# One decoder layer on one core: the router's work and weight splits of eleven experts placed among the cross attention

**Trace summary.** The page is one execution under the profiler, slowest core; times in us unless marked ns, Lnnn a source line. Parts: engine busy times, 40 slices in busy tenths (PEclk is TensorE's granted clock), DMA queues, the critical chain, the costliest instruction groups (busy, mean ns, idle before and its releaser), DMA issues.

```text
span 775.7 us, 14196 instructions
## 1 busy us (share of the span) xinstructions
PE 592.6 (76%) x4866; PEld 349.9 (45%) x4866; DVE 451.3 (58%) x846; ACT 389.8 (50%) x860; POOL 198.7 (26%) x330
## 2 busy tenths in 40 slices
PE   3668988998889888988997875877403999999910
PEld 1343433433243343333336664757403777777700
DVE  2466755857255767676223555656793555555558
ACT  1303545655545555565774546564413676766600
POOL 2310004010020000021531520301003576666532
PEclk9877999999899999999998997887555999999965
DMA  6560000006032000001555264206642122222263
GB/s 207 108 137 2 2 1 1 2 4 120 1 79 45 2 2 1 1 2 41 126 122 86 77 128 142 99 16 221 213 144 101 63 90 84 86 87 83 63 237 115
DMA packets 34112, 60.90 MB, mean 79 GB/s; under 512 B 4996, under 2 KB 23853, under 8 KB 33148
## 3 DMA queue, kind: packets, MB, share of 16 engines
q1 hardware_dynamic: 26144, 42.24, 21.0%
q0 software_dynamic: 4320, 11.80, 4.9%
q10 hardware_dynamic: 3580, 5.96, 2.2%
HBM read 43.21 MB, written 16.38 MB: 77 GB/s over the span
## 4 chain that ended last, share of the span: by engine, by line
PE 50%; DVE 21%; DMA 15%; issue 6%; POOL 3%; ACT 3%; SPq 1%; ACTq 1%; DVEq 0%; POOLq 0%
PE ps L1226 9%; PE ps L1265 8%; PE ps L1247 6%; DMA XN<-by_token,index 5%; DVE nmx L931 5%; PE ps L1378 5%; PE ps L1293 3%; DMA BIGBUF<-query_parts 3%; DVE nm L931 3%; PE ps L1391 3%; DVE BIGBUF L1132 3%; PE ps L1229 2%; DMA BIGBUF<-in_L_ffn_w_dram 2%; PE ps L1171 2%; PE ps L1250 2%
## 5 line engine op out<-in xcount | busy, mean ns | idle before, releaser
L754 ACT ACTIVATE ARENA<-ps 128x512 f32<-128x512 f32 (+1 forms) x264 | 150.9, 598 | 101.1 <-PE ps L1247 49.9
L931 DVE TENSOR_REDUCE nmx<-ps 128x2 f32<-128x1024 f32 (+3 forms) x108 | 126.1, 1182 | 69.8 <-PE ps L1229 36.6
L1226 PE MATMUL ps<-BIGBUF 96*128 96x512 bf16 (+3 forms) x384 | 103.8, 344 | 27.3 <-DVE nm L931 8.2
L931 DVE TENSOR_REDUCE nm<-ps 128x12 f32<-128x924 f32 (+4 forms) x76 | 73.9, 987 | 66.2 <-PE ps L1229 33.2
L1247 PE MATMUL ps<-BIGBUF 99*128 99x512 bf16 x288 | 104.9, 393 | 0.3 <-ACT ARENA L754 0.3
L1265 PE MATMUL ps<-ARENA,XN 128*32 128x512 f32 x432 | 78.8, 617 | 0.5 <-ACT ARENA L754 0.2
L624 POOL CAST MP<-nm 128x16 bf16<-128x16 f32 x32 | 8.1, 253 | 268.7 <-DVE scratch L940 144.6
L1378 PE MATMUL ps<-XN,BIGBUF 128*128 128x128 f16 x1080 | 70.4, 224 | 4.9 <-DVE XN L1089 2.9
L1226 PEld LDWEIGHTS ps<-BIGBUF 96*128 96x128 bf16 x384 | 36.9, 103 | 81.1 <-DVE nmx L931 21.5
L1378 PEld LDWEIGHTS ps<-XN,BIGBUF 128*128 x1080 | 66.1, 100 | 7.3 <-DVE XN L1089 3.5
L639 POOL DMA_INDIRECT by_choice<-XN,dest x45 | 52.2, 1160 | 41.1 <-DVE XN L1110 40.5
(11 more groups left out here) (222 smaller groups left out, 1056.3 us busy)
## 6 DMA issues: line engine op xcount, KB each, us to landing
XN<-in_L_ffn_w_dram SPq DMA_DIRECT2D x14, 512.0 KB, 5.5
query_parts<-BIGBUF SPq DMA_DIRECT2D x16, 384.0 KB, 2.5
BIGBUF<-query_parts SPq DMA_DIRECT2D x8, 768.0 KB, 7.8
BIGBUF<-query_parts SPq DMA_DIRECT2D x8, 512.0 KB, 10.0
STG<-in_L_ffn_w_dram SPq DMA_DIRECT2D x8, 512.0 KB, 4.6
BIGBUF<-in_L_ffn_w_dram SPq DMA_DIRECT2D x6, 512.0 KB, 5.7
X<-in_x_dram SPq DMA_DIRECT2D x4, 512.0 KB, 5.4
BIGBUF<-query_parts SPq DMA_DIRECT2D x8, 256.0 KB, 11.4
```

Of the source, the lines that this page charges most:

```text
L754: nc.scalar.activation(PRING[q % RING][0:rows], bank(q % RING_AT)[0:rows], ACT.Exp, scale=SCALE).then_inc(p_ready, 1)
L931: ins = nc.vector.tensor_reduce(dst.rearrange("p (a h) -> p a h", a=width), ps[:, ring_home[o]:ring_home[o] + width, 0:nh * ns].rearrange( ...
L1226: ins = mm(o_[:, a * ns:(a + 1) * ns], QT[0:KQ, c, h, col:col + P], keys, start=a == 0, stop=not diag and a == nh - 1, skip_group_check=True)
```

**Timings so far.**

- median of 3 runs: 776.82 us (774.55 to 777.37)
- the profiled execution's own time: 777.66 us
- its span in the profile: 775.7 us
- TensorE busy: 592.6 us (76%)
- VectorE busy: 451.3 us (58%)
- ScalarE busy: 389.8 us (50%)
- GpSimd busy: 198.7 us (26%)
- VectorE's share of the chain that ended last: 21%

**Computes.**

```python
x = x + attention(layernorm(x))                 # x: (2, 1024, 256), 16 heads of 16
x = x + cross_attention(layernorm(x), ctx)      # ctx: (2, 77, 256)
h = layernorm(x)                                # the experts' part from here, N = 2048 tokens
logits = h @ gate_w.T                           # 14 experts
probs = softmax(logits)
top2_p, top2_i = top_k(probs, 2)
w = top2_p / maximum(top2_p.sum(-1), 1e-10)
hh = gelu(einsum('nd,edf->nef', h, w1) + b1)    # w1: (14, 256, 512)
out = einsum('nef,efd->ned', hh, w2) + b2       # w2: (14, 512, 256)
x = x + clip(h + w[:, 0] * out[n, top2_i[:, 0]] + w[:, 1] * out[n, top2_i[:, 1]], -100, 100)
```

**Modification.**

- The router's work is cut by chunks. Normalization, transposes, logits, their maximum and exponential are entries of the list, 5.5 to 7.5 places behind the last tile of each chunk; softmax and choices run once for tiles 0 to 11 ("rs", among the last cross-attention tile's entries) and once for 12 to 15. The ranking matmuls are cut in the same way. GpSimd's router constants are made at the start of the cross-attention.
- The weights come through three staging buffers. Eleven experts are loaded and split from the start of the cross-attention on, in the order of ROUNDS; the last three (slots 6, 7, 9) around its last tiles, the last of them partly in the middle of the index computation.
- Buffers are laid out anew, so that staging and finished splits do not meet what is still in use; the router's small arrays move into a free part of XT.
- The comparison of rows is cut in four, each followed by its eight matmuls; the row indices are found before the tile table (TE), no longer after it. The weights of the two choices are normalized after the first `turn` of the expert stage, and the wait for the second bias stands at its third step.

```diff
@@ -45,10 +45,10 @@
     WPE = C * F
     assert LAT == P and WPE == FC * D and KQ <= 96 and HG * P == 512 and S <= SP
 
-    HIGH_AT = (0, 1, 2, 3, 11, 12, 14, 15)
-    MIDDLE = len(HIGH_AT) // 2
-    EARLY = 6
-    LATE = E - EARLY
+    ROUNDS = ((8, 0), (11, 0), (10, 1), (0, 0), (1, 1), (12, 0), (13, 1), (2, 0), (3, 1), (4, 0), (5, 1), (6, 0), (7, 1), (9, 2))
+    ROUND_AT = ((0.3, 3.0), (4.7, 7.4), (6.7, 9.3), (9.0, 11.5), (11.0, 13.5), (13.2, 15.7), (15.2, 17.6), (17.3, 19.8),
+                (19.3, 21.8), (21.4, 24.3), (23.4, 26.2))
+    assert len(ROUNDS) == E
...
-        STG = [sb("STG", [P, 2 * WPE])[:], XN[:].rearrange("p n d -> p (n d)")]
+        STG = sb("STG", [P, 2 * WPE])
         RING = 8
-        PRING = [PR[:, a, u, :] for a in range(3) for u in range(2)] + [STG[0][:, u * 512:(u + 1) * 512] for u in range(2)]
-        KV2 = STG[0][0:S, 2 * 512:2 * 512 + B * 2 * D].rearrange("p (b d) -> p b d", b=B)
-        EARLY_STG = [STG[1], STAGE]
+        PRING = [PR[:, a, u, :] for a in range(3) for u in range(2)] + [STG[:, u * 512:(u + 1) * 512] for u in range(2)]
+        YF = STG[:, 2 * 512:4 * 512].rearrange("p (a t) -> p a t", a=2)
+        STAGES = [BIGBUF[:, 9 * 2 * WPE:10 * 2 * WPE], XN[:].rearrange("p n d -> p (n d)"), STG[:]]
...
             for n in range(NC):
-                put.append((done[number[("X", 4 * n + 3)]] + 6.2, ("pow", n + 2 * NC, 0)))
-            for k in range(EARLY):
-                free = max(tail[k % 2] + 1 + 4 * (k // 2), done[number[("X", 4 * (k // 2) + 3)]] + 1)
-                put += [(free + 0.03, ("load", k, 0))]
-                put += [(free + d + 0.04, (what, k, h)) for d, what, h in
-                        ((2, "high", 0), (2.5, "high", 1), (3, "low", 0), (3.5, "low", 1))]
+                put += [(done[number[("X", 4 * n + 3)]] + d, o) for d, o in (
+                    (5.5, ("pow", n + 2 * NC, 0)), (5.8, ("xn3", n, 0)), (6.2, ("rx", n, 0)), (6.6, ("rx", n, 1)),
+                    (6.7, ("xd", n, 0)), (7.3, ("rl", n, 0)), (7.35, ("lg", n, 0)), (7.5, ("ex", n, 0)))]
+            z = done[number[("S", N - 1)]]
+            put.append((z + 10.3, ("rc", 0, 0)))
+            for k, (at, high) in enumerate(ROUND_AT):
+                put += [(z + d, (what, k, h)) for d, what, h in
+                        ((at, "load", 0), (high, "high", 0), (high + 0.5, "high", 1), (high + 1, "low", 0), (high + 1.5, "low", 1))]
+            end = done[number[("X", N - 1)]]
+            put += [(z + 26.0, ("load", E - 3, 0)), (z + 27.8, ("load", E - 2, 0)), (end + 3.0, ("load", E - 1, 0)),
+                    (end + 0.5, ("high", E - 3, 0)), (end + 1.6, ("high", E - 3, 1)), (end + 2.2, ("high", E - 2, 0)),
+                    (end + 3.1, ("high", E - 2, 1)), (end + 7.6, ("high", E - 1, 0)), (end + 7.7, ("high", E - 1, 1)),
+                    (end + 1.0, ("rs", 0, 0)), (end + 1.5, ("low", E - 3, 0)), (end + 2.6, ("rs", 0, 1)),
+                    (end + 5.3, ("low", E - 3, 1)), (end + 6.0, ("low", E - 2, 0)), (end + 6.1, ("low", E - 2, 1))]
             put.sort(key=lambda o: o[0])
 
             out, moved, home, before, users, at = [], set(), {}, {}, [None] * RING_BANKS, 0
...
                 elif kind == "load":
...
+                    slot_, a = ROUNDS[n]
+                    if use(n) > 0:
+                        sp.wait_ge(raw_low[a], use(n))
+                    elif a == 0:
+
+                        sp.wait_ge(st_full, unit_at[(number[("S", N - 1)], 4 * quads(N - 1) - 1)] + 1)
+                    elif a == 1:
+                        sp.wait_ge(ring_full, full_at[("xt", 2 * NC - 1, 1)])
+                    else:
+                        sp.wait_ge(pv_done, len(quad_at))
+                        sp.wait_ge(yf_turned, 2 * N)
+                    sp.dma_start(STAGES[a][:, 0:WPE].rearrange("p (c f) -> p c f", c=C),
+                                 w1[slot_].rearrange("(c p) f -> p c f", p=P)).then_inc(raw_loaded[a], 16)
+                    sp.dma_start(STAGES[a][:, WPE:2 * WPE].rearrange("p (c f) -> p c f", c=FC),
...
+                elif kind == "rc":
+                    router_constants()
...
-            router_constants()
             pool.wait_ge(index_ready, 1)
             pool.wait_ge(x3_stored, 16 * 4)
-            pool.wait_ge(w["lo_ready"], CREDIT + LATE)
+            for a in range(3):
+                pool.wait_ge(raw_low[a], USES[a])
             AFTER = 5
...
+                elif kind == "rx":
+                    full(o)
+                    nc.scalar.copy(XT[:, :, k * 2 * P:(k + 1) * 2 * P],
+                                   slot_of(o).rearrange("p (c t) -> p c t", c=C)).then_inc(xt3_ready, 1)
+                elif kind == "xd":
+                    act.wait_ge(x3_ready, 4 * n + 4)
+                    act.dma_start(XD.rearrange("(p n) d -> p n d", n=N)[:, 4 * n:4 * n + 4, :],
+                                  XN3[:, 4 * n:4 * n + 4, :]).then_inc(x3_stored, 16)
+                elif kind == "ex":
+                    act.wait_ge(lg_ready, n + 1)
+                    nc.scalar.activation(ex[:, 4 * n:4 * n + 4, :], lg[:, 4 * n:4 * n + 4, :], ACT.Exp).then_inc(ex_ready, 1)
                 elif kind == "high":
...
-            act.wait_ge(rt["lg_ready"], CREDIT + 1)
-            nc.scalar.activation(ex[:], lg[:], ACT.Exp).then_inc(rt["ex_ready"], 1)
-
-            for k in range(MIDDLE, LATE):
-                act.wait_ge(stg_loaded[k % 2], 32 * (k // 2 + 1))
-                nc.scalar.activation(W16[:, EARLY + k, :, 0, :], STG[k % 2].rearrange("p (m x) -> p m x", m=2), ACT.Copy,
-                                     scale=UP).then_inc(w["hi_ready"], 1)
+                    ins.then_inc(raw_high[a], 1)
+            nc.scalar.activation(scratch_act[:, 0:1], ones_act[:], ACT.Gelu)
 
 
             def turn(u, c):
...
+            def low_parts(n, m):
+
+                slot_, a = ROUNDS[n]
+                dve.wait_ge(raw_high[a], 2 * use(n) + m + 1)
+                ins = nc.vector.scalar_tensor_tensor(out=W16[:, slot_, m, 1, :],
+                                                     in0=STAGES[a].rearrange("p (m x) -> p m x", m=2)[:, m, :],
+                                                     scalar=UP, in1=W16[:, slot_, m, 0, :], op0=ALU.mult, op1=ALU.subtract)
+                if m == 1:
+                    ins.then_inc(raw_low[a], 1)
+
+            def probabilities(lo, hi):
+
+                rows = slice(lo, hi)
+                link(nc.vector.tensor_reduce(lsum[:, rows], ex[:, rows], AX_X, ALU.add))
+                link(nc.vector.reciprocal(lmax[:, rows], lsum[:, rows]))
+                link(nc.vector.tensor_tensor(pr[:, rows], ex[:, rows], wide(lmax[:, rows], hi - lo), ALU.mult))
+                for t in range(lo, hi):
+                    ins = nc.vector.max(top[:, t, :], pr[:, t, :])
+                link(ins)
+
+            def choices(lo, hi):
+
+                rows = slice(lo, hi)
+                for t in range(lo, hi):
+                    ins = nc.vector.max_index(tix[:, t, :], top[:, t, :], pr[:, t, :])
+                link(ins)
+                link(nc.vector.tensor_copy(rank[:, rows], tix[:, rows, 0:2]))
+                dve.wait_ge(consts, 2)
+                for k in range(2):
+                    ins = nc.vector.tensor_tensor(hot[:, k, rows], iotaf[:, 0:E].unsqueeze(1).to_broadcast([P, hi - lo, E]),
+                                                  wide(rank[:, rows, k], hi - lo), ALU.is_equal)
+                link(ins)
+                nc.vector.tensor_tensor(hotb[:, rows], hot[:, 0, rows], hot[:, 1, rows], ALU.add).then_inc(hot_ready, 1)
 
             for o in order:
                 kind, n, k = o
@@ -964,62 +1006,30 @@
                         link(ins)
...
-            for t in range(N):
-                if t % 4 == 0:
-                    dve.wait_ge(rstd_ready, power_at[("X", t // 4)] + 1)
-                nc.vector.tensor_scalar(XN3[:, t, :], X[:, t, :], mv3[:, t, 0:1], rstd3[:, t:t + 1],
-                                        ALU.subtract, ALU.mult).then_inc(rt["xn_ready"], 1)
...
-            def low_parts(k):
-                dve.wait_ge(w["hi_ready"], CREDIT + k + 1)
-                nc.vector.scalar_tensor_tensor(out=W16[:, EARLY + k, :, 1, :], in0=STG[k % 2].rearrange("p (m x) -> p m x", m=2),
-                                               scalar=UP, in1=W16[:, EARLY + k, :, 0, :], op0=ALU.mult,
-                                               op1=ALU.subtract).then_inc(w["lo_ready"], 1)
-
-            for k in range(MIDDLE):
-                low_parts(k)
...
+                elif kind == "xn3":
+                    dve.wait_ge(rstd_ready, power_at[("X", n)] + 1)
+                    for t in range(4 * n, 4 * n + 4):
+                        nc.vector.tensor_scalar(XN3[:, t, :], X[:, t, :], mv3[:, t, 0:1], rstd3[:, t:t + 1],
+                                                ALU.subtract, ALU.mult).then_inc(x3_ready, 1)
+                elif kind == "lg":
+                    rows = slice(4 * n, 4 * n + 4)
```

(135 more changed lines are left out.)

134 lines of the change are left out of this document (43 added, 91 removed).

**Outcome.** The kernel now needs 1.3% less time.

Over the runs of both kernels on the same chips the changed kernel took 764.67 us (median of 5, 764.3 to 770.21) against 775.51 us (median of 5, 772.14 to 777.37): a ratio of 0.9865, 95% interval 0.9838 to 0.9892, so 1.1 to 1.6% faster. The prediction had said 753 us. The profiled execution of the changed kernel was the slowest of its five: 770.21 us, with a span of 768.2 us.

What follows compares the result with a forecast made beforehand. The prediction took a serial VectorE chain between the cross-attention and the first expert matmul as the bound. A tail 28 us shorter and a cross-attention 4 us longer gave net 24 us off 776.8: 753 us, range 739 to 768.

Steps and rivals of the forecast that it cites:

- The tail loses 30 us, 28 after a slower gather.: Last cross-attention add to first expert matmul, 64.3 us: falls to about 33 to 34 us, less 2 us for the gather.
- The load of the second bias slows the first gather by 2 us.: Before the expert stage: this load now starts just before the first gathers and may cost them 2 us.
- The cross-attention gets 4 us longer.: Five more splits and three quarters of the router's transposes and logits mostly find room there, costing the stage 4 us.
- Weights loaded earlier take away some waits.: In the cross-attention: earlier weight loads remove some waits, part of the reason for only 4 us longer; no separate size.
- The rest stays.: From the first expert matmul to the end: the forecast sum gave this part no gain or loss.
- The strongest way to a slower kernel: In the cross-attention: added work queues instead of filling gaps, 11 + 11 + 16 us, 38 against 28, giving 787 us; slower 0.05.

Runs made afterwards that it cites:

- splits small: Changed kernel with all loads kept, but its eleven rounds split only 4 columns each on ScalarE and VectorE: stage 112.8 us.
- loads made small: Changed kernel with all splits kept, but rounds 1 to 10 load only 4 columns of 128 rows instead of 1 MB each: stage 119.9 us.
- An attempt to take only ScalarE's wait for a load away: Changed kernel with rounds 3 to 10 and the loads of the next two put two places later in the list: 763.08 us, stage 130.2 us.

**Why the prediction was right in direction and wrong in size.**

The kernel got faster by 11 us where 24 were forecast. **The main cause of the measured outcome**: the chain behind the attention got 26 us shorter, and the cross-attention beside which the work was put got 17 to 22 us longer (113.0 us before, 130.2 and 135.0 us in two profiles), through both kinds of moved work: with the router's work of three chunks put back behind the attention it took 122.7 us, and with the five added weight rounds left out 120.9 us (a single profile is good to about 5 us here). What grew there is TensorE's busy time, by 14 to 20 us, while its idle time grew by 2 to 4 us. About 7 us are the router's own matmuls (estimated for the full clock). The other 7 to 14 us are the same matmuls at a lower granted clock: TensorE's busy time at the half clock was 28.0 us before and 41.3 and 55.3 us after.

- *The tail loses 30 us, 28 after a slower gather.* This held: 64.3 to 38.0 us, 26 us less. The ranking of counts began 15 us after the last add (estimated 13); counts to slots took 4.5 us as before; the comparisons from 571.3 to 579.3 took 8.0 us (7.7). The logits of the last chunk were the small miss, 3.6 instead of 2.8 us: the row that was used held 32 matmuls, which were not all of them, for the changed kernel has 48 in the cross-attention and 16 behind it.
- *The load of the second bias slows the first gather by 2 us.* The gather's transfer took 5.57 us where it had taken 2.72. The size fits; that the bias load is the reason was not tried by itself.
- *The cross-attention gets 4 us longer.* This is the step that failed: the term was mis-sized, for it measured 17 to 22 us. The prediction took TensorE's 45, VectorE's 33 and ScalarE's 33 busy us of 58 as room, and let most of the added work fill gaps. The added work was counted too low for VectorE: 11 us of splits, where its busy time grew by 21 us (58.7 to 79.8 us), because the router's normalizations and maxima were left out; ScalarE's grew by 16 us (57.9 to 73.6 us). The router's 72 matmuls, counted at 16 us, took 11.6 and 9.5 us in the two profiles. What was wrong is that TensorE had little room for them: its idle time did not shrink but grew by 2 to 4 us. And a term was missing, the granted clock, which fell from 0.85 to 0.81 and 0.77, so that TensorE's old work took longer too. Its busy time went from 85.9 to 99.7 and 105.8 us. With the splits small it was 89.0 us for the same instructions, at a clock of 0.88.
- *Weights loaded earlier take away some waits.* In the cross-attention they did not: ScalarE's single longest wait for a load was 7.9 us before and 6.3 us after, and TensorE's waits for the small transfers of the maxima grew from 3.8 to 9.6 and 8.9 us. With the loads made small the latter were 4.5 us, and the cross-attention fell to 119.9 us; yet with the splits small they were 12.6 us in the shortest one, 112.8 us.
- *The rest stays.* It got 3 to 4 us shorter. The second expert tile's first matmuls took 1.51 us instead of 2.74, because the full clock was granted by then, and the activation table that ScalarE loaded on the chain before (1.28 us) was now loaded while it had nothing else to do. Together these are 2.6 us; what remains was not followed.
- *The strongest way to a slower kernel, added work queueing one behind another (38 us against 28), 787 us.* It was half right: the added work cost about half of that, and TensorE's idle time, where queueing would show, grew by only 2 to 4 us. With the router's work of three chunks put back behind the attention, and only the eleven splits left there, the kernel did become slower, 785.5 us: in that arrangement, with the chunks' chains one after another behind the attention, the splits alone in the cross-attention did not pay for themselves.

How do the added rounds, in which TensorE takes no part, lengthen its busy time and the stage? One link is shown and is small; the larger part goes with the clock, and why the clock was lower is not shown.

First, GpSimd. Four small operations of GpSimd stand between each tile's maxima and its scores. They took 24.4 us over the stage with the splits, 12.7 us before and 10.0 us without them. Those that started beside a low half of a split on VectorE ended within 0.08 us of its end (one at 490.98 against 490.92 us). The Trainium skill, "SBUF — State Buffer", section "Who interferes with whom", says that a VectorE instruction with two SBUF inputs contends with a GpSimd instruction that reads SBUF; the low half of a split has two SBUF inputs, and the trace agrees: 731 ns on average for a cast that takes 196 ns without splits. But TensorE waited for these operations 7.6 and 9.2 us after the change and 5.2 us before it, and with the weight loads made small 11.3 us in a cross-attention of only 119.9 us. By these waits this link is worth a few microseconds.

Second, the clock. In the first profile of the changed kernel, counted from the start of the stage, TensorE had gaps of 4.2 us at 58.3, 1.9 at 74.4, 1.8 at 86.6 and 2.1 at 109.5, and the half clock began in or just behind them, at 62.0, 75.6, 89.3 and 113.2, for 6.8 to 13.7 us each. With the splits small, the 40 us from 68 to 108 had no such gap and the full clock throughout. The Trainium skill, "TensorE: Matmul & The Clock Gate", "Part 1: The HAM clock gate", says that the throttled state is the default and activity releases it. The trace agrees behind the attention, where TensorE was busy for 10.8 of 38 us and had the half clock.

But such gaps do not explain the difference between the kernels. TensorE was without work for more than 0.8 us twelve times in the stage before the change, thirteen and fifteen times after it, twelve times with the loads small, thirteen with five rounds left out, and six with the splits small; the time at the half clock was 34, 63 and 49, 32, 29 and 28 us. With the loads small a gap of 2.1 us, 97.3 us into the stage, was followed by 19 us at the full clock. Two profiles of the same kernel differ by 13 us at the half clock, so part of this cost changes from one execution to the next.

What stays open: why the clock fell more often after the change, and how far that is the rounds' work, their loads or chance. The router's work (7.5 to 12.3 us when it was taken out) and the five added rounds (9.3 to 14.1 us) add up to 17 to 26 us, about what was lost. The other two effects overlap with the second of these: loads small 10.3 to 15.1 us, all eleven splits small 17.4 to 22.2 us, which takes out the six splits of the kernel before as well. An attempt to take only ScalarE's wait for a load away moved it to another load instead and left the cross-attention at 130.2 us; with the splits small ScalarE waited 9.7 us for loads and the stage was the shortest of all.

**What to carry to other kernels.**

Work moved off a serial chain into a stage with idle engines is not free even if it fits there: count what the work adds to the engine that bounds the stage at the clock that it gets there, and look at the granted clock of the stage before and after. Here 26 us left the chain and 17 to 22 us came back. Before splits or casts with two on-chip inputs are put on VectorE beside another stage, look for small GpSimd operations on that stage's path; their mean time in the profile tells whether they are being held up, and the bounding engine's wait for them tells what that can cost.

**What the hardware showed unexpectedly.**

- The same 1140 TensorE instructions were busy for 89.0 us in one kernel and 99.7 or 105.8 us in another that differed only in work of VectorE and ScalarE. With the part at the half clock counted half, they are 78 to 79 us in all three profiles.
- A GpSimd cast of 128x16 elements took 196 ns with no split beside it and up to 1.11 us with one, ending within 0.1 us of the split's end. All 16 of the small operations that started beside a low half did so in one profile, and none of the other 32 took over 0.22 us.
- One unaltered kernel had a cross-attention of 135.0 us in one profile and 130.2 us in another, by TensorE's granted clock (0.77 and 0.81), so that a single profile cannot tell apart variants that differ by less than 5 us in such a stage.
